# First two adjacency tiles and x loaded in transfers to 128 partitions, and ScalarE's first table load and W1 copy ahead of its issue of the third tile

## The edit

For tiles 0 and 1 a transfer no longer carries one quarter of the columns (32 partitions) for all rows of a part, but one block of 32 rows for all four quarters (128 partitions, 128 KB); ScalarE and SyncE issue alternate blocks. Tile 0 keeps its 16 transfers of 128 KB; tile 1 has 16 of 128 KB where it had 8 of 256 KB. x for the layer norm comes in two transfers of 128 KB to 128 partitions for each tile, where it came in four of 64 KB to 32 partitions, in all tiles. ScalarE runs a one-element copy into a new tile, and the copy of W1, before it waits for tile 0's transposes and issues its half of tile 2. Tiles 2 to 15 of adj are loaded as before.

```diff
+        no_use = sb("no_use", [P, 1])
...
-        def load_first_rows(queue, t, quarters, part):
-            n = ROW_PARTS[t]
-            rows, size = TN // n, RB // n * QC
-            src = adj[0, t * TN + part * rows:t * TN + (part + 1) * rows, :] \
-                .rearrange("(k i) (q c) -> q i k c", i=32, q=Q)
-            for q in quarters:
-                dst = raw[32 * q:32 * q + 32, t, part * size:(part + 1) * size].rearrange("p (k c) -> p k c", c=QC)
-                queue.dma_start(dst, src[q]).then_inc(s_raw_first[t][part], 16)
-
-        def load_x_quarters(queue, t, quarters):
-
-            src = x[t // 2].rearrange("(q a j b) d -> q j a (b d)", q=Q, j=32, b=2)
-            a = slice(HB // 2 * (t % 2), HB // 2 * (t % 2) + HB // 2)
-            for q in quarters:
-                dst = x_perm[32 * q:32 * q + 32, half(t), :].rearrange("p (a b) d -> p a (b d)", b=2)
-                queue.dma_start(dst, src[q][:, a]).then_inc(s_xp[t % 2], 16)
+        def load_blocks(queue, t, blocks, done):
+
+            for k in blocks:
+                row = t % 2 * TN + 32 * k
+                src = adj[t // 2, row:row + 32, :].rearrange("i (q c) -> q i c", q=Q)
+                dst = raw[:, t % 2, k * QC:(k + 1) * QC]
+                queue.dma_start(dst, src).then_inc(done, 16)
+
+        def load_first_rows(queue, t, share, part):
+
+            n = RB // ROW_PARTS[t]
+            load_blocks(queue, t, range(part * n + share, (part + 1) * n, 2), s_raw_first[t][part])
+
+        def load_x_pairs(queue, t, pairs):
+
+
+            src = x[t // 2].rearrange("(q a j b) d -> a q j (b d)", q=Q, j=32, b=2)
+            for a in pairs:
+                a += HB // 2 * (t % 2)
+                dst = x_perm[:, 2 * a:2 * a + 2, :].rearrange("p b d -> p (b d)")
+                queue.dma_start(dst, src[a]).then_inc(s_xp[t % 2], 16)
...
-                load_x_quarters(sp, t, (2, 3) if t < 2 else range(Q))
+                load_x_pairs(sp, t, (1,) if t < 2 else range(2))
...
-                        load_first_rows(sp, t, (2, 3), part)
+                        load_first_rows(sp, t, 1, part)
...
             for t in range(F32_TILES):
-                load_x_quarters(act, t, (0, 1))
+                load_x_pairs(act, t, (0,))
             for part in range(ROW_PARTS[0]):
-                load_first_rows(act, 0, (0, 1), part)
+                load_first_rows(act, 0, 0, part)
             load_biases(act)
             for part in range(ROW_PARTS[1]):
-                load_first_rows(act, 1, (0, 1), part)
+                load_first_rows(act, 1, 0, part)
             load_e1(act)
             load_e2(act)
+            act.wait_ge(s_setup, 3)
+
+            nc.scalar.activation(no_use[:, :], ln_eps[:, :], copy)
+            weight_high(0)
             act.wait_ge(s_tp, MB)
             load_adj(act, 2, (0, 1))
-            weight_high(0)
             h_hi(0)
```

More of the change, by code:

```diff
@@ L444, in add_diagonal @@
                     for part in ((0,), (1, 2, 3))[i]:
-                        pool.wait_ge(s_raw_first[0][part], 16 * Q)
+                        pool.wait_ge(s_raw_first[0][part], 16 * RB // ROW_PARTS[0])
                         diagonal(0, part // 2, part % 2 * HB, part % 2 * HB + HB)
                 elif t == 1:
-                    pool.wait_ge(s_raw_first[1][i], 16 * Q)
+                    pool.wait_ge(s_raw_first[1][i], 16 * RB // ROW_PARTS[1])
                     diagonal(1, i, 0, MB)
@@ L588, in ln1_stats @@
             def ln1_stats(t):
-                dve.wait_ge(s_xp[t % 2], (t // 2 + 1) * (16 * Q))
+                dve.wait_ge(s_xp[t % 2], (t // 2 + 1) * (16 * 2))
                 steps = Steps(dve, s_ln1, t * LN_STEPS)
```

## What the kernel has to compute

```python
# x (8, 1024, 128), adj (8, 1024, 1024), all float32
x = x + gnn(layernorm(x), adj)        # gnn: h = (1 + eps) * x + adj @ x ; relu(h @ W1 + b1) @ W2 + b2
x = x + ffn(layernorm(x))             # ffn: router 128-64-6, softmax, the best 2 of 6 experts weighted;
                                      # each expert is relu(. @ w1 + b1), relu(. @ w2 + b2), . @ w3 + b3
```

## Where the time went without the edit

| | before |
|---|---|
| time, median of 3 runs | 445.25 us (442.65 to 445.86) |
| time of the profiled execution | 443.32 us |
| its span | 441.5 us |
| mean granted TensorE clock | 0.988 |
| TensorE matmul busy | 419.2 us, 95% |
| VectorE busy | 350.6 us, 79% |
| ScalarE busy | 319.3 us, 72% |
| GpSimd busy | 306.0 us, 69% |
| adj transfers of 128 KB, ScalarE's / SyncE's queue, issue to landing | 5.0 / 5.4 us |
| adj transfers of 256 KB, the same | 8.1 / 9.9 us |

### Its profile

How to read it: one execution, slowest core, us unless ns; L and a number is a source line. 1 busy time by engine, 2 the same in 40 slices (tenths; PEclk the granted TensorE clock), 3 DMA queues, 4 the chain that set the end, 5 groups by cost and what they waited for, 6 DMA issues and landing times.

```text
span 441.5 us, 8039 instructions
## 1 busy us (share of the span) xinstructions
PE 419.2 (95%) x2482; PEld 364.4 (83%) x2482; DVE 350.6 (79%) x1034; ACT 319.3 (72%) x751; POOL 306.0 (69%) x266
## 2 busy tenths in 40 slices
PE   6678969999999999999999999999999999999996
PEld 6666647888888889888888889888888889887886
DVE  5646969988897989898897988898897987656743
ACT  0047977797879788797969789697969786566551
POOL 2137997997987969696987969696987957512221
PEclk9959999999999999999999999999999999999999
DMA  7998969949768785969676786859676242141451
GB/s 219 276 250 160 212 134 228 215 150 202 211 150 194 187 191 167 183 179 207 194 163 180 181 168 189 194 172 209 199 157 162 99 102 97 31 145 32 143 182 42
DMA packets 72103, 74.57 MB, mean 169 GB/s; under 512 B 9544, under 2 KB 65628, under 8 KB 72060
## 3 DMA queue, kind: packets, MB, share of 16 engines
q1 hardware_dynamic: 66834, 69.85, 64.2%
q10 hardware_dynamic: 5226, 4.21, 3.9%
HBM read 69.25 MB, written 4.78 MB: 168 GB/s over the span
## 4 chain that ended last, share of the span: by engine, by line
PE 84%; SPq 5%; POOL 4%; DMA 3%; ACT 3%; DVE 1%; issue 1%; ACTq 0%
PE bank L1149 20%; PE bank L1042 18%; PE bank L1044 17%; PE bank L1043 17%; PE bank L1089 6%; DMA x_perm<-x 3%; PE bank L1112 3%; SPq L266 2%; PE bank L1096 2%; POOL adj_lo L463 2%; PE bank L1158 1%; SPq L258 1%; POOL h1e_lo L470 1%; PE bank L1058 1%; SPq L367 1%
## 5 line engine op out<-in xcount | busy, mean ns | idle before, releaser
L463 POOL TENSOR_TENSOR adj_lo<-adjT,adj_hi 128x512 fp32r<-128x512 f32 x112 | 144.3, 1299 | 12.1 <-ACT adj_hi L835 11.9
L470 POOL TENSOR_TENSOR h1e_lo<-h1e,h1e_hi 128x512 fp32r<-128x512 f32 x48 | 63.0, 1313 | 79.5 <-ACT h1e L945 79.5
L1149 PE MATMUL bank<-e_sb,h2e 128*128 128x128 f32 x768 | 99.4, 276 | 0.0
L944 ACT ACTIVATE h1e_hi<-bank,bias_cols 128x512 fp32r<-128x512 f32 x96 | 65.7, 684 | 45.8 <-PE bank L1044 45.4
L1149 PEld LDWEIGHTS bank<-e_sb,h2e 128*128 128x128 f32 x768 | 94.3, 192 | 3.2
L662 DVE SCALAR_TENSOR_TENSOR h2e<-bank,neg_eb,gate_all 128x512 f32<-128x512 f32 x96 | 70.6, 736 | 13.3 <-DMA gate_all<-gate_rows 8.0
L580 DVE STREAM_TRANSPOSE adjT<-raw 128x512 f32<-128x512 f32 x112 | 73.8, 685 | 3.3 <-POOL adj_lo L463 3.3
L835 ACT ACTIVATE adj_hi<-adjT 128x512 fp32r<-128x512 f32 x112 | 68.3, 628 | 0.0
L945 ACT ACTIVATE h1e<-bank,bias_cols 128x512 f32<-128x512 f32 x96 | 65.5, 683 | 0.0
L1042 PE MATMUL bank<-adj_hi,xn_lo 128*128 128x512 f32 x112 | 46.8, 418 | 3.7 <-POOL adj_lo L463 3.5
L652 DVE TENSOR_TENSOR h1e_lo<-h1e,h1e_hi 128x512 fp32r<-128x512 f32 x48 | 41.4, 863 | 7.1 <-ACT h1e L945 6.9
(11 more groups left out here) (119 smaller groups left out, 808.1 us busy)
## 6 DMA issues: line engine op xcount, KB each, us to landing
raw<-adj SPq DMA_DIRECT2D x54, 512.0 KB, 9.2
gate_all<-gate_rows SPq DMA_DIRECT2D x48, 512.0 KB, 5.5
x<-x SPq DMA_DIRECT2D x16, 256.0 KB, 2.8
y_out<-y SPq DMA_DIRECT2D x16, 256.0 KB, 5.8
x_perm<-x SPq DMA_DIRECT2D x60, 64.0 KB, 3.1
raw<-adj ACTq DMA_DIRECT2D x8, 128.0 KB, 5.0
raw<-adj SPq DMA_DIRECT2D x8, 128.0 KB, 5.4
raw<-adj ACTq DMA_DIRECT2D x4, 256.0 KB, 8.1
```

The costliest lines, as they stand in the source:

```text
L463: nc.gpsimd.tensor_tensor(adj_lo[:, n % SLOTS, :], adjT[:, n % RING, :], adj_hi[:, n % SLOTS, :].bitcast(F32), ALU.subtract).then_inc(s_ad ...
L470: nc.gpsimd.tensor_tensor(h1e_lo[:, e % 2, :], h1e[:, e % 2, :], h1e_hi[:, e % 2, :].bitcast(F32), ALU.subtract).then_inc(s_h1lo["pool"], 1)
L944: nc.scalar.activation(h1e_hi[:, e % 2, :], z1[e % 2][:, :], ACT.Relu, bias=eb1_col[:, e:e + 1])
L1149: last = mm(acc[:, n], h2e[:, e % 2, n], e3_sb[:, e, :], start=(e == 0 and k == 0), stop=False, skip_group_check=True)
```

## Forecast, written ahead of the run

It took the first 45 us to decide the time, bounded by ScalarE's order and data supply. Gains of 1.6 and 0.9 us, perhaps more from the clock, stood against the data bound; it forecast 2.4 us net, 442.9 us, range 437.5 to 446.0.

## Timing with the edit

The kernel now needs 11.7% more time.

| | before | after |
|---|---|---|
| median | 445.56 us (442.65 to 450.32, 4 runs) | 496.56 us (495.58 to 497.27, 4 runs) |
| ratio | 1 | 1.117, 95% interval 1.111 to 1.123 |
| span of the profiled execution | 441.5 us | 495.5 us |
| TensorE matmul busy | 419.2 us | 431.3 us |
| TensorE without a matmul (span less busy) | 22.3 us | 64.2 us |

The 54.0 us of span are 41.9 us more of idle TensorE and 12.1 us more for the same 2482 matmuls, which ran in part at the lower clock level. From the page of after, the span in 40 slices of 12.4 us: busy tenths of TensorE, its granted clock, the DMA engines' busy share, and what they moved.

What follows compares the result with a forecast made beforehand.

Steps and rivals of the forecast that it cites:

- the supply of data at the start: First 45 us: queues full at 306 then 241 GB/s, last x_perm holding the chain until 36.9 us; could return most of 2.5 us.
- two cases for transfers to 128 partitions: Start: if no faster, the data bound returns most of 2.5 us; if 4.5 MB move a tenth faster, it comes 1.5 us sooner.
- nothing behind the first 45 us is touched: After the start: the change alters nothing there except two issues of x per tile; no size given.
- TensorE is busy without a break from 45 us on: From 45 us to the end: TensorE was taken to have no idle stretch.
- what the start wins reaches the end undiminished: Start to end: time saved in the first 45 us should shorten the whole kernel by the same amount.
- ScalarE's new order takes 1.6 us off TensorE's idle time: Start: with table load and W1 moved ahead, the aggregate's copy begins at about 21.1 us, not 22.69; 1.6 us saved.
- tile 0 comes 0.9 us sooner by fewer issues of x ahead: Start: fewer x issues before the first adj block, awaited by GpSimd for 7.19 us, bring tile 0 perhaps 0.9 us forward.
- the clock might hold: Clock 0.50 between 25 and 30 us: a shorter idle stretch may keep it up, saving 1 to 3 us of half-speed matmuls.
- the strongest way to the other side: Start: 128-partition transfers go slower under full queues, x_perm and tile 2 land 4 us later; about 449 us; no separate chance.
- the net gain is 2.4 us: Whole kernel: expected net saving of 2.4 us, giving 442.9 us.

## Looking back

### Why the prediction was wrong

The prediction was 442.9 us, in a range of 437.5 to 446.0; the time was 496.56 us. The step that failed is the supply of data at the start. It weighed two cases for transfers to 128 partitions, that they move no faster, or a tenth faster than the old ones, and took the bytes alone as their cost; how a transfer is spread over the DMA engines was no term of it. They moved at less than a third of the rate: 89 GB/s between 10 and 20 us, against 292 GB/s before.

The main cause: the new sources have an outermost dimension of 4 (the column quarters of adj, the quarters of x's rows), and such transfers keep only about a quarter of the 16 DMA engines busy (share 0.27 against 1.13). With nothing changed but the order in which 128 source rows are walked, as 16, 8 or 4 groups, the kernel took 451.1, 469.0 and 495.6 us, the engines' share between 10 and 20 us was 1.14, 0.62 and 0.27, and a transfer left 16, 9 and 5 increments of its semaphore. The Trainium skill ("DMA: Bandwidth & Descriptors", section "Why a DMA increments its semaphore by 16 and not by 1") states that the number of engines is the largest up to 16 that divides the slowest dimension of source and destination; the three shares, 1.14, 0.62 and 0.27, agree with it. The diff held this number: `q` was moved in front of `i`.

Point by point:

- That nothing behind the first 45 us is touched but two issues of x for each tile: wrong. In the whole change TensorE was busy 4.6 us less between 100 and 200 us, all of it before 160 us, and 3.1 us less between 200 and 400. With x's transfers alone changed it lost nothing there, and with adj's alone 0.2 us and nothing. The first part came back (4.3 us) with the source in 4 groups and not in 8 or 16, so it goes with both narrow transfers together; no run says which wait it is. The second is another matter: with 16 groups, where the transfers are not narrow, it was 3.6 us. It is there in all five kernels that have the change's one-element tile (0.6 to 3.6 us), and in none of the three without it; their 1 KB packets took a median of 89 ns, against 79 to 80. The tile was no term of the prediction. That it is the cause is likely and was not tried by itself.
- That TensorE is busy without a break from 45 us on: a misreading. Before, it was busy 49.27 of the 55 us from 45 to 100.
- That what the start wins reaches the end undiminished: no run won anything, but losses did reach it. With adj's two tiles alone changed the kernel took 478.2 us beside 445.4, and with x alone 459.0 beside 446.6; behind 100 us TensorE was full in both (at least 99.79 of the next 100 us). 4.2 MB of adj cost 32.8 us; the small x cost 12.4 us, since the first sum waits for the normalized x, which began 7.2 us late.
- That ScalarE's new order takes 1.6 us off TensorE's idle time: wrong. It took ScalarE's issue of tile 2 as a fixed 3.86 us. With the order (and its one-element tile) alone changed the issue took 5.59 us, the aggregate's copy began at 22.71 us instead of 22.69, and the time was 449.5 us beside 446.6. Either the issue lasts until the full queue has room, whatever stands around it, or it was longer because transfers were slower in this kernel from its start; no run parts the two.
- That tile 0 comes 0.9 us sooner by fewer issues of x ahead: in the change its first block came 8.2 us later (first addition on the diagonal at 16.89 us against 8.70). With 16 groups, and as few issues of x, it came at 8.32 us; with the old issues and only ScalarE's order changed at 8.58. So the term was at most 0.4 us, under half the size.
- That the clock might hold: it fell further. The granted clock was 0.50 between 15 and 20 us, where TensorE had no matmul, and 0.73 as a mean of the first 100 us against 0.95 before. The same matmuls took 12.1 us more, which is the part of the loss that is not idle time.
- That the strongest way to the other side is slower transfers at about 449 us: it named the direction, and was short by 47 us, since it priced the transfers as somewhat delayed and not as spread over fewer engines. With the spread whole, at 16 groups, the kernel took 451.1 us, so 128 partitions gave no gain that shows. Nor did they cost anything that shows: between 10 and 20 us they moved 266 GB/s, and the old transfers moved 292 in the kernel before and 253 in the one with ScalarE's order and the tile alone changed. The old transfers, four quarters of 32 partitions in flight on two queues, already filled the engines (share 1.13).
- That the net gain is 2.4 us: this was not worked out. The two gains of 1.6 and 0.9 us make 2.5, of which the prediction itself says that the supply of data returns most if the transfers are no faster.

Alone, adj's transfers cost 32.8 us, x's 12.4 us and ScalarE's order with the tile 2.9 us, together 48.1 of the 51.0 us.

### What to carry to other kernels

Before a transfer is reshaped, read the outermost dimension of both sides as the instruction carries it: here 4 in place of 32 on the source side cost over two thirds of the bandwidth (89 GB/s against 292), with the same bytes, the same 1 KB runs and better-looking 128 partitions. In a profile the sign is waits for DMA together with a low and flat busy share of the DMA engines, and issues that last several times longer than others of the same size. An issue time read from a trace with full queues can be mostly a wait for room; don't subtract it as a fixed cost. And an edit that is meant to move instructions should not add a tile on the way, or be run with the tile alone as well: here the two can't be told apart.

### What was not expected of the hardware

- A DMA issue on SyncE or ScalarE can last as long as the queue needs to take it. The same 128 KB transfer with the same 128 runs took a median of 599 ns to issue on SyncE with 16 groups and 2770 ns with 4. With 4 groups the first issue for tile 0 took 815 ns and the first for tile 1, behind a stretch of small transfers, 562 ns; 11 of the 16, all of one form, took over 2.6 us. So the length is not the work of describing the runs. At 4 groups two queues, each with 128 KB per 2.77 us, make 95 GB/s, near the 89 GB/s that the window shows.
- A transfer that keeps few engines busy can also hold up what is issued behind it: with x alone changed, adj's unchanged 128 KB transfers of SyncE's queue took a median of 9.4 us to land, where they took 5.4 us. On ScalarE's queue, with a changed x ahead of them too, they took 5.3 us against 5.0; why the queues differ is open.
- In the five kernels with one more tile of one element per partition, 1 KB packets between 100 and 400 us took a median of 89 ns, and in the three without it 79 to 80 ns. That the tile does this, by the places of the tiles behind it, is a guess; nothing else that lasts through the kernel sets the two groups apart.
